# Batch 0's states: first B by TensorE, C products and W1's low parts shared out among the engines

### Which function is being tuned?

```python
u = silu(conv(in_proj(ctx)));  B, C, dt = x_proj(u)
delta = softplus(dt_proj(dt) + bias)
state = state * exp(delta * A) + (delta * u) * B      # over 256 steps
y = (sum_n state * C + D * u) * silu(layernorm(x))
x = x + y;  f = layernorm(x);  g = normalized top 6 of softmax(f @ router)
out = x + mean_shared(relu(f @ w1 + b1) @ w2 + b2) + sum_routed(g * (relu(f @ w1 + b1) @ w2 + b2))
```

### Which lines change?

All of it acts on batch 0's part and on the splitting of W1. TensorE forms the first pair of B rows, broadcast over the partitions, by a matmul with a column of the identity, and ScalarE copies it to `bt`; the load of that pair is gone. `delta` and `du` are formed in halves. The products with C of units 3, 6, 8 and 11 are done by GpSimd, from a scan result that is written to the idle `hg` buffers instead of `dA`. The sums of the two halves lie in two banks (`acc` and `misc`), and the first is used before the second is done. For chunks 2 to 5 of W1 the low part is formed by TensorE as identity times the chunk plus minus identity times its high part, and copied by ScalarE. `nb1` of batch 0 moves to ScalarE and behind the first decays. The clip of batch 1 works in the bank `acc`. The last W1 chunk is split ahead of the clip, and twelve `warm` matmuls are gone.

```diff
+POOLED = [3, 6, 8, 11]
+BY_PE = [2, 3, 4, 5]
...
 HEAD = [(("warm", None, 11), 0), ("xin", 0), (("warm", None, 16), 0), ("cv0", 0), (("taps", 1, KC), 0), (("warm", "conv_done", 6), 0), ("econv", 0), ("uclip", 0),
-        (("warm", "uclip_done", 8), 0), ("usig", 0), ("b2h", 0), ("w1h", 0), ("w1l", 0), (("warm", "usig_done", 4), 0), ("u", 0), ("stats", 0), ("b2l", 0), ("xall", 0),
-        ("dtl", 0), ("b2s", 0), ("w1h", 0), ("w1l", 0), ("dt", 0), ("sp", 0), ("over", 0), ("rs1", 0), ("w1h", 0), ("delta", 0), ("nb1", 0)]
+        (("warm", "uclip_done", 8), 0), ("usig", 0), ("b2h", 0), ("w1h", 0), ("w1l", 0), (("warm", "usig_done", 4), 0), ("minus", 0), ("u", 0), ("stats", 0), ("b2l", 0), ("xall", 0),
+        ("dtl", 0), ("b2s", 0), ("w1h", 0), ("w1l", 0), ("dt", 0), ("rows", 0), ("sp", 0), ("over", 0), ("bt0", 0), ("delta", 0)]
 HEAD += [(("bu", 0, _k), 0) for _k in range(KD)]
 for _c in range(NC):
     HEAD += [(("decay", _c, _k), 0) for _k in range(KD)]
     HEAD += [(("bu", _c + 1, _k), 0) for _k in range(KD)] if _c + 1 < NC else []
-    HEAD += [("w1l", 0)] if _c in (1, 3, 5, 6, 7) else []
-    HEAD += [(n, 0) for n in ((), (), ("zz",), ("ez1",), ("ez2",), ("ez3",), ("zmul",), ())[_c]]
-    HEAD += [("w1h", 0)] if _c in (1, 2, 4, 5) else []
+    HEAD += [("w1l", 0)] if _c == 7 else []
+    HEAD += [("w1p", 0)] if _c in (1, 2, 4, 5) else []
+    HEAD += [("w1e", 0)] if _c in (2, 3, 5, 6) else []
+    HEAD += [(n, 0) for n in (("rs1", "nb1"), (), ("zz",), ("ez1",), ("ez2",), ("ez3",), ("zmul",), ())[_c]]
+    HEAD += [("w1h", 0)] if _c in (0, 1, 2, 4, 5) else []
     HEAD += [("xin", 1), ("cv0", 1)] if _c == NC - 1 else []
     for _k in range(KD):
         HEAD += [(("scan", _c, _k), 0), (("prod", _c, _k), 0)]
     HEAD += [(("sum", _c - 1), 0)] if _c else []
-HEAD += [("w1h", 0), ("w1l", 0), (("warm", None, 12), 0), (("sum", NC - 1), 0), ("w1h", 0), ("w1l", 0), ("w1h", 0), ("w1l", 0),
+HEAD += [("w1h", 0), ("w1l", 0), (("sum", NC - 1), 0), ("w1h", 0), ("w1l", 0), ("w1h", 0), ("w1l", 0),
          (("taps", 1, 2), 1), (("warm", None, 22), 0), ("w1h", 0), ("x1", 0), ("mean", 0), (("warm", None, 13), 0), (("taps", 2, 3), 1),
-         ("centre", 0), ("sq", 0), ("w1l", 0), (("taps", 3, KC), 1), ("var", 0), ("econv", 1), ("uclip", 1), ("r2", 0),
-         (("warm", None, 31), 0), ("norm", 0), ("usig", 1), ("xh", 0), ("logits", 0), ("w1h", 0), ("w1l", 0), ("u", 1), ("xl", 0),
+         ("centre", 0), ("sq", 0), ("w1l", 0), (("taps", 3, KC), 1), ("var", 0), ("econv", 1), ("w1h", 0), ("w1l", 0),
+         ("uclip", 1), ("r2", 0),
+         (("warm", None, 31), 0), ("norm", 0), ("usig", 1), ("xh", 0), ("logits", 0), ("u", 1), ("xl", 0),
          ("top", 0), ("ex", 0), ("xall", 1), ("gates", 0), ("dtl", 1)]
...
+        minus = sb("minus", [P, P], F32R)
...
+        ysum0 = [acc[:, 0, :], misc[:, 1, :]]
...
+        def e_of(b):
+
+            return acc if type(b) is int and b == 1 else e1
...
+        def by_pool(b, c, k):
+            return first(b) and c * KD + k in POOLED
+
+        def state(b, c, k):
+
+            return flat(hg[:, POOLED.index(c * KD + k)]) if by_pool(b, c, k) else flat(dA[k][:])
...
+                    if b + c == 0 and dst is bt:
+                        continue
...
+                            wait_prod(pe, 0, c * KD + k + 1)
+                        mm = pe.matmul(ysum0[k], ident, (pr, ya)[c % 2][:, k, j * L:(j + 1) * L],
+                                       start=c + j == 0, stop=c == NC - 1 and j == 1, skip_group_check=True)
+                    if c == NC - 1 and k == 0:
+                        mm.then_inc(S["half_summed"], 1)
                 mm.then_inc(S["y_added"], 1)
 
+            lower = list(BY_PE)
+
+            def lower_w1(i):
+                pe.wait_ge(S["minus_done"], 1)
+                pe.wait_ge(w1h_done, i + 1)
+                if BY_PE.index(i):
+                    pe.wait_ge(w1e_done, BY_PE.index(i))
+                high = w1h[:, i * WCH:(i + 1) * WCH, :].rearrange("p t m -> p (t m)")
+                for h in range(2):
+                    for j in range(2):
+                        part = slice((2 * h + j) * L, (2 * h + j + 1) * L)
+                        pe.matmul(z[1 + h][:, j, :], ident, stage[:, i % WRING, part], start=j == 0, stop=False, skip_group_check=True)
+                    for j in range(2):
+                        part = slice((2 * h + j) * L, (2 * h + j + 1) * L)
+                        mm = pe.matmul(z[1 + h][:, j, :], minus[:], high[:, part], start=False, stop=True, skip_group_check=True)
+                mm.then_inc(S["w1p_done"], 1)
...
+                elif name == "rows":
+                    for j in range(2):
+                        mm = pe.matmul(z[1][:, j, :], ident[0:NBC, j:j + 1].broadcast_to([NBC, P]), xd[0:NBC, :], start=True, stop=True)
+                    mm.then_inc(S["rows_done"], 1)
...
-                    act.activation(e1[:], cv[:], ACT.Exp, scale=-1.0).then_inc(S["econv_done"], 1)
+                    act.activation(e_of(b)[:], cv[:], ACT.Exp, scale=-1.0).then_inc(S["econv_done"], 1)
...
+                        u = (c - 1) * KD + k
+                        if first(b) and u in POOLED:
+                            act.wait_ge(S["scan_done"], u + 1)
+                        else:
+                            act.wait_ge(S["prod_done"], b * NC * KD + u + 1 - (sum(v < u for v in POOLED) if first(b) else len(POOLED)))
...
+                elif name == "minus":
+                    act.activation(minus[:], ident, ACT.Copy, scale=-1.0).then_inc(S["minus_done"], 1)
+                elif name == "w1e":
+                    i = evicted.pop(0)
+                    act.wait_ge(S["w1p_done"], BY_PE.index(i) + 1)
+                    for h in range(2):
+                        ins = act.activation(w1l[:, i * WCH + 2 * h:i * WCH + 2 * h + 2, :].rearrange("p t m -> p (t m)"),
+                                             flat(z[1 + h][:]), ACT.Copy)
+                    ins.then_inc(w1e_done, 1)
+                elif name == "bt0":
+                    act.wait_ge(S["rows_done"], 1)
+                    act.activation(bt[:, 0], z[1][:], ACT.Copy).then_inc(ld_b[0], 16)
+                elif name == "nb1" and first(b):
+                    act.wait_ge(S["rs1_done"], 1)
+                    act.activation(nrs1[:], rs1[:], ACT.Copy, scale=-1.0).then_inc(S["nrs1_done"], 1)
+                    act.wait_ge(S["nrs1_done"], 1)
+                    for k in range(KD):
+                        ins = act.activation(nb1[:, k:k + 1], mv[:, k, 0:1], ACT.Identity, scale=nrs1[:, k:k + 1])
+                    ins.then_inc(S["nb1_done"], 1)
...
-                    dve.tensor_scalar(e1[:], e1[:], BIG, 1.0, ALU.min, ALU.add).then_inc(S["uclip_done"], 1)
+                    dve.tensor_scalar(e_of(b)[:], e_of(b)[:], BIG, 1.0, ALU.min, ALU.add).then_inc(S["uclip_done"], 1)
...
+                    if first(b):
+                        fr.then(dve.tensor_tensor(delta[:, 0, :], xdt[:, 0, :], sp[:, 0, :], ALU.add))
+                        dve.tensor_tensor(du[:, 0, :], delta[:, 0, :], u[:, 0, :], ALU.mult).then_inc(S["du0_done"], 1)
+                        dve.tensor_tensor(delta[:, 1, :], xdt[:, 1, :], sp[:, 1, :], ALU.add).then_inc(S["delta1_done"], 1)
+                        dve.wait_ge(S["delta1_done"], 1)
+                        dve.tensor_tensor(du[:, 1, :], delta[:, 1, :], u[:, 1, :], ALU.mult).then_inc(S["delta_done"], 1)
...
-                    dve.tensor_tensor_scan(flat(dA[k]), flat(dA[k]), bu[:, (c * KD + k) % BURING, :], 0.0, ALU.mult,
+                    dve.tensor_tensor_scan(state(b, c, k), flat(dA[k][:]), bu[:, (c * KD + k) % BURING, :], 0.0, ALU.mult,
                                            ALU.add).then_inc(S["scan_done"], 1)
-                elif name[0] == "prod":
+                elif name[0] == "prod" and not by_pool(b, *name[1:]):
...
+                        dve.wait_ge(S["half_summed"], 1)
+                        dve.wait_ge(S["prod_done"], NC * KD - len(POOLED))
                     else:
                         dve.wait_ge(S["y_folded"], b * NC * KD)
                     dve.wait_ge(ld_xT, b * 16 + 16)
-                    ysum = acc if first(b) else y
-                    for k in range(KD):
-                        bk.did(dve.scalar_tensor_tensor(xc[:, k, :], u[:, k, :], dd[:, k:k + 1], ysum[:, k, :], ALU.mult,
+                    for k in range(KD):
+                        if first(b) and k:
+                            dve.wait_ge(S["y_added"], NC)
+                        ysum = ysum0[k] if first(b) else y[:, k, :]
+                        bk.did(dve.scalar_tensor_tensor(xc[:, k, :], u[:, k, :], dd[:, k:k + 1], ysum, ALU.mult,
...
+            todo = [i for i in range(NW) if i not in BY_PE]
...
+                elif name[0] == "prod" and by_pool(b, *name[1:]):
+                    c, k = name[1:]
+                    wait_bc(pool, ld_c, b, c)
+                    if c > 1:
```

(85 more changed lines are left out.)

### What does the profiler show before the change?

The page is one execution under the profiler, slowest core; times in us unless marked ns, Lnnn a source line. Parts: engine busy times, 40 slices in busy tenths (PEclk is TensorE's granted clock), DMA queues, the critical chain, the costliest instruction groups (busy, mean ns, idle before and its releaser), DMA issues.

```text
span 380.8 us, 6888 instructions
## 1 busy us (share of the span) xinstructions
PE 354.3 (93%) x2293; PEld 319.9 (84%) x2293; DVE 268.0 (70%) x455; ACT 218.9 (57%) x545; POOL 201.8 (53%) x159
## 2 busy tenths in 40 slices
PE   7437689999999999999999999999999998999997
PEld 4224367899999989999999899999999898999996
DVE  2579888999999547699977566899763645454454
ACT  2578764777864436477644446496424346665662
POOL 0289997178996102389962002799830033445442
PEclk9958899999999999999999999999999999999999
DMA  7498761159623223898322144964222144333310
GB/s 223 141 308 251 248 213 59 56 188 309 209 79 84 83 59 103 231 323 224 102 83 83 55 118 160 328 217 140 83 84 83 43 146 117 100 86 91 104 57 28
DMA packets 30825, 54.26 MB, mean 142 GB/s; under 512 B 3306, under 2 KB 8654, under 8 KB 30798
## 3 DMA queue, kind: packets, MB, share of 16 engines
q1 hardware_dynamic: 30798, 53.93, 46.9%
HBM read 52.60 MB, written 1.31 MB: 142 GB/s over the span
## 4 chain that ended last, share of the span: by engine, by line
PE 81%; DVE 8%; POOL 5%; issue 2%; ACT 2%; DMA 1%; SPq 0%; DVEq 0%; POOLq 0%; ACTq 0%
PE acc L552 36%; PE z L574 12%; PE z L576 11%; PE z L575 11%; PE dA L552 4%; POOL bu L957 3%; POOL w1l L937 2%; DVE dA L792 2%; PE misc L472 1%; DVE cv L756 1%; PE acc L450 1%; PE dA L486 1%; DMA ctxT<-in_ctx 1%; PE misc L526 1%; DVE b2F L776 1%
## 5 line engine op out<-in xcount | busy, mean ns | idle before, releaser
L552 PE MATMUL acc<-hg,w 128*128 128x256 f32 x564 | 133.5, 379 | 0.0
L712 ACT ACTIVATE z<-z,par 128x256 f32<-128x256 f32 x188 | 75.8, 439 | 82.8 <-PE z L576 82.5
L574 PE MATMUL z<-xh,w1l 128*128 128x256 f32 (+1 forms) x376 | 118.1, 314 | 0.0
L552 PEld LDWEIGHTS acc<-hg,w 128*128 128x128 f32 x564 | 102.4, 190 | 11.2
L957 POOL TENSOR_TENSOR bu<-bt,du 128x512 f32<-128x512 f32 x64 | 81.0, 1278 | 54.7 <-DMA bt<-bc 37.0
L894 DVE TENSOR_TENSOR hg<-z,gt 128x512 f32<-128x512 f32 x88 | 60.5, 688 | 64.9 <-ACT z L712 63.7
L576 PE MATMUL z<-xh,w1h 128*128 128x256 f32 (+1 forms) x376 | 106.2, 282 | 0.0
L575 PE MATMUL z<-xl,w1h 128*128 128x256 f32 (+1 forms) x376 | 105.9, 282 | 0.0
L792 DVE TENSOR_TENSOR_SCAN dA<-dA,bu 128x512 f32<-128x512 f32 x64 | 78.2, 1222 | 6.6 <-POOL bu L957 6.0
L574 PEld LDWEIGHTS z<-xh,w1l 128*128 128x128 f32 x376 | 71.2, 189 | 3.8 <-issue 2.2
L575 PEld LDWEIGHTS z<-xl,w1h 128*128 128x128 f32 x376 | 70.8, 188 | 1.6
(11 more groups left out here) (135 smaller groups left out, 410.0 us busy)
## 6 DMA issues: line engine op xcount, KB each, us to landing
w<-in_w SPq DMA_DIRECT2D x92, 256.0 KB, 2.8
bt<-bc SPq DMA_DIRECT2D x32, 256.0 KB, 5.0
ct<-bc SPq DMA_DIRECT2D x32, 256.0 KB, 5.7
stage<-in_w SPq DMA_DIRECT2D x11, 512.0 KB, 6.1
gt<-gates SPq DMA_DIRECT2D x14, 128.0 KB
xr<-in_xr SPq DMA_DIRECT2D x4, 256.0 KB, 6.1
x<-in_xT SPq DMA_DIRECT2D x4, 256.0 KB, 4.9
out<-x SPq DMA_DIRECT2D x3, 256.0 KB, 6.9
```

What stands on the lines that cost most here:

```text
L552: mm = pe.matmul(total(b, k), weights, h, start=t + n == 0 and (k == 0 or final_batch(b)), stop=last, skip_group_check=True)
L574: pe.matmul(z[p % ZB][:, i, :], w1l[:, t, one], xh_, start=k == 0, stop=False)
L712: ins = act.activation(z[p % ZB][:, i, :], z[p % ZB][:, i, :], ACT.Relu, bias=b1[:, t:t + 1])
```

### How long did it take before?

| | us |
|---|---|
| time, median of 3 | 382.17 |
| the profiled execution's own time | 382.66 |
| its span | 380.8 |
| TensorE matmul busy | 354.3 (93%) |
| VectorE busy | 268.0 (70%) |
| ScalarE busy | 218.9 (57%) |
| GpSimd busy | 201.8 (53%) |
| first scan of batch 0 starts at | 23.41 |
| its last product starts at | 54.61 |
| first matmul of the first layer starts at | 68.73 |

### What did the forecast say?

Batch 0's coupled loop of GpSimd, ScalarE and VectorE paces to about 55 us, then one chain to the first layer, then TensorE. Gains of 0.3 + 0.45 + 0.1 + 0.5 and 0.2 make 1.5 us: 380.6 us, range 378.7 to 382.1.

### What happened to the run time?

About level: a run takes 0.34% less time than it did.

The changed kernel takes 381.5 us (median of 20 runs, 378.81 to 382.08), the kernel before 382.13 us (20 runs on the same chips, 381.32 to 383.23). The ratio is 0.9966 (95% interval 0.9953 to 0.9978): 0.3% faster, where 380.6 us was predicted. The runs of the changed kernel are not one cluster. Nine of them take 378.81 to 379.76 us (median 379.44), at a mean granted TensorE clock of 0.982 to 0.986; eleven take 381.44 to 382.08 us (median 381.77), at 0.976 to 0.978. The profiled run is one of the slower eleven (381.69 us, span 379.8 us). Of 40 runs of the kernel before beside the experiments, those at 0.973 to 0.978 have a median of 382.24 us and those at 0.982 one of 381.83 us, only 0.4 us apart. None took between 379.76 and 381.44 us: the median is the lower edge of the slower group, and the predicted 380.6 us lies in the gap.

The account below looks back on a forecast made before the run.

Parts of the forecast that it names:

- the step on the loop of batch 0's scans: Batch 0's loop: ScalarE, about 29 us of work against VectorE's 28.5 us, is late ahead of two scans; 0.3 us gain.
- The stated way to a slower kernel: Batch 0's loop: evictions wait for TensorE at low clock, each delaying two decays; loop ends 2.5 us later, kernel 383.2 us.
- Four products moved to GpSimd: In batch 0's loop, moving four products to GpSimd takes 2.8 us from VectorE; most is given back to late ScalarE.
- The estimate of 1.2 us an eviction: ScalarE in the loop: four evictions at 1.2 us each, estimated from the 1.04 us of a 1024-wide copy.
- the 0.5 us of an earlier first scan: Start of batch 0's loop: an earlier start of 0.5 us, mostly given back together with VectorE's 2.8 us.
- Behind the loop 0.45, 0.1, 0.5 and 0.2 us were to be won: Behind batch 0's loop: 0.45 us skip-term wait, 0.1 clip, 0.5 negated maximum with xd wait and spread gates, 0.2 smaller gaps.
- Nothing was forecast for the time behind 74 us: From about 74 us TensorE is busy to the end, so only time won ahead of that counts.

Follow-up runs that it names:

- the changed kernel with the old places: Changed kernel with its two new tensors allocated behind all others, so every other SBUF tensor stands where the kernel before has it; 380.99 us, ratio 0.9959.
- 512 bytes: Kernel before with only the unused new tensor of 512 bytes a partition; one profiled run, 383.03 us.

### Why was the prediction right in its direction, and where it missed?

The prediction was 380.6 us. The measured 381.5 us lies in its range, but the step on the loop of batch 0's scans was off by 1.4 us in the profiled run, and 0.9 us from a cause that it did not have made up for a part of this. That the number came out so near is in part luck: the 20 runs took either 378.8 to 379.8 us or 381.4 to 382.1 us, and 380.6 us is the time of neither group.

**The loop was to end 0.3 us sooner, with ScalarE as the late engine.** This step failed. In the profiled run it took 33.13 us from the first scan to the last product, against 31.20 us before, so that its last product started 1.07 us later instead of 0.3 us sooner. The step looked for the price only on ScalarE, where it had scans late by 1.5 us ahead of the seventh and 1.7 us ahead of the thirteenth. The trace has 1.7 us of waits for decays altogether, 1.15 us of them ahead of the thirteenth scan and none ahead of the seventh. What it left out of the likeliest case is TensorE's program order: the sum of a stage stands behind the step that forms W1's low part, which stands behind ScalarE's eviction of the step before. VectorE's products wait 3.7 us for those sums. With only the sums put ahead of that step these waits were gone, the kernel took 379.59 us and the loop 30.54 us. With the evictions cut to 16 columns it took 378.57 us, with both edits 377.79 us. So ScalarE's load was a cost as well, as argued, and its worth was partly paid out through TensorE. One thing these runs do not separate: each of the three also had TensorE at full clock from 44 to 48 us, where the changed kernel's profiled run had 0.57, and the changed kernel's own quicker runs took 379.44 us with the sums where they were. Against the slower runs the new order is worth 2.2 us, against the quicker ones nothing that shows in the time.

**The stated way to a slower kernel** was that evictions would wait for TensorE at the low clock and delay decays. Half of this happened. TensorE was at the low clock (granted 0.57 from 44 to 48 us), after it had stood idle for 1.97 us and run fp32 matmuls almost without a break before that, and the sum behind that step's matmuls started 3.95 us after them, against 2.20 us where the same step ran at full clock (37.80 to 40.00 us). One eviction waited 1.07 us for it. But the dearer result was the product that waited 2.42 us for the sum. The Trainium skill (TensorE: Matmul & The Clock Gate, Part 1) says that the clock's changes come at varying points of one and the same kernel, because what decides them does not start with the kernel. The 20 runs agree: nine at a mean clock of at least 0.982 took 379.44 us in the median, eleven at 0.978 or less 381.77 us. That the low stretch in mid-loop is what divides these runs is argued and not shown, as only a slower one has a trace. It fits in size: without four microseconds at 0.57 the mean clock of the profiled run would be an estimated 0.982 instead of 0.978, as in the quicker runs, and the step would be 1.75 us shorter, of the 2.3 us between the groups. Filling TensorE's gaps, with the order kept, held the mean clock at 0.995 or more and took 380.48 us, between the two, but it delayed the W1 step itself by 0.9 us and still had the clock at 0.57 from 32 to 36 us.

**Four products moved to GpSimd were to take 2.8 us from VectorE.** Right as VectorE's work (four times 0.69 us). On the path it was less: with them back the kernel took 383.54 us and the loop grew by 1.94 us. They carry the gain, as without them the kernel is slower than the one before. The estimate of 1.2 us an eviction was a little high (1.06 us), and the 0.5 us of an earlier first scan came as 0.36 us (0.86 less the 0.50 us by which this run's first load landed sooner).

**Behind the loop 0.45, 0.1, 0.5 and 0.2 us were to be won.** Right: these are the wait ahead of the skip term, the clip, the negated maximum with TensorE's wait for xd, and smaller gaps, and they gave 0.63 us to the first layer and 0.54 us from there to the third pair, 1.17 us against 1.25. The clip fell from 1.90 to 0.70 us once it worked in PSUM, beside the same GpSimd subtractions, and, as forecast, some 0.1 us came of it: from the skip term to the first operation behind the clip 7.61 us passed before and 7.51 us after. The last W1 copy now stands ahead of the variance's logarithm and held it back by 0.26 us (its sum was done at 63.37 us, it started at 63.63 us). The Trainium skill (GPSIMD Engine Reference, 8. Key points) says that GpSimd shares its SBUF interfaces with VectorE, for VectorE instructions in a 2-port mode or with two SBUF inputs; the trace agrees in that the one-input clip lost 1.20 us of its time when its operands left SBUF, and in that the same clip in SBUF took 0.43 us in batch 0, where GpSimd was idle. In which mode it ran no trace shows. In the same way the negated maximum (128x2) took 1.44 us while GpSimd subtracted and 0.17 us while it was idle.

**Nothing was forecast for the time behind 74 us**, on the ground that TensorE is busy to the end (0.9 or more of every slice but one, at 0.8, where the last batch begins). A busy engine can still change its pace: the last batch gave 0.66 us and the batches before it 0.24 us. The change allocates a new tensor of 8 bytes a partition ahead of most others. The kernel before with only the two new tensors, unused, took 381.18 us instead of 382.04 us, and with the 8 bytes alone the pairs of the last batch were 2.82 us apart instead of 2.86 us.

So the measured outcome is this. In the profiled run the kernel is 1.0 us faster than the one before: 1.17 us of the shorter chain behind the loop, 0.36 us of the earlier first scan, 0.90 us of placement and 0.50 us of an earlier first load, less the 1.93 us by which the loop became longer. Without the placement and the earlier load, of which the change meant neither, this run would have been 0.4 us slower than the kernel before. So the 0.4 us that the slower eleven runs gain are luck, while the 2.7 us of the quicker nine are more than the placement gives. The main reason that only 0.6 us of the median remain is that the sums of the states stand behind the W1 matmuls on TensorE, where in the profiled run VectorE's products wait 3.7 us for them: with the sums ahead the kernel took 379.59 us instead of 381.5 us and had no run above 380.15 us. How much of these 1.9 us is the order and how much the low clock, which came with it, stays open.

### What carries over to other kernels?

Work given to an idle engine stands in that engine's program order: look at what is listed behind it, and put what others wait for first. An eviction that frees a PSUM bank for the next such step ties two engines together, so count its wait as well as its time. When a change allocates anything, compare a stretch that it doesn't touch before and after; if that has moved, run the old kernel with the new allocation alone. And when the runs of a kernel fall into two groups, compare group with group before a difference of medians is put down to an edit: an edit that only makes the slow group rarer looks like one that makes every run faster.

### What did the runs show of the hardware that was not expected?

Eight bytes of SBUF ahead of its operands changed TensorE's pace in the last batch, where both layers run on split fp32r operands: 24 matmuls a pair in 2.86 us (119 ns each) or in 2.82 to 2.83 us (118 ns). The pace followed the 8 bytes in all kernels that were looked at: 62.83 us from the residual of batch 2 to the last batch's in the kernel before and in the changed kernel with the old places, 62.81 us with 512 bytes, 62.18 us with 8, 62.13 us with both and 62.17 us in the changed kernel. Which operand it is, and why, stays open. In the batches before it the same shift brought 0.24 to 0.26 us: 240.52, 240.51 and 240.50 us with the old places (the kernel before, the changed kernel with them, and 512 bytes), 240.27, 240.26 and 240.28 us with 8 bytes, with both and in the changed kernel. The Trainium skill (SBUF — State Buffer, Operand start alignment) asks for a start at a multiple of the element size and says that this is about legality, not speed; both placements meet it, and here they differ in speed.

The busy shares hide all of this: GpSimd was 53% busy before and 52% after, TensorE 93% and 94%, while the loop changed by 1.9 us.
